# Sequence model kernel: bias matmuls in quadrants, a constant added on GpSimd, five weight buffers and a new order of products

## The diff under test

- The bias product of a pair of banks was two matmuls of 128 x 128 x 512. It becomes four of 64 x 64 x 512, one for each quadrant of the array; for odd heads the two sequences' rows are swapped in the stored sum, which takes two half additions on VectorE. A semaphore counts the four.
- Gradients, sums and the constant rows are stored by parity, so the strided views go; the constant rows are loaded so from DRAM.
- The constant row of the targets is no longer a fourth matmul of `project_targets`; GpSimd adds it to the stored targets (`shift_targets`), and VectorE waits for GpSimd there.
- The bias of the state projection moves from a one-row matmul into ScalarE's activations.
- Expert tiles use five weight buffers in place of three.
- On TensorE `query_bias` stands on its own ahead of the turned queries, the output products stand elsewhere, and in the last block three pieces change place; VectorE normalises the last block's third query chunk before the last weight update and not after it.

```diff
...
-        shift = sb("shift", [HALF + 1, NH * HD], F32R)
-        both = sb("both", [HALF + 1, P], F32R)
...
-        gb = got[:, 0].rearrange("p k d -> p (k d)")
-
+        gb = sb("gb", [P, NH * HD])
...
-        xp_b = xgT[0:1, 1, 0:96]
-        ones = xgT[0:1, 0, :]
+        xp_b = small[0:96, 378:379]
...
+        WBUF = 5
+
+        def wbuf(k):
+            n = k % WBUF
+            return wtile[:, n] if n < 3 else got[:, n - 1].rearrange("p (a k) d -> p a (k d)", a=2)
...
+            ring_pair("t", i, 3, r_act)
             if i == NBLK - 1:
                 ring.append((("fin", 0, 0), r_dve))
-            ring_pair("t", i, 3, r_act)
...
+        def heads_of(t):
+
+            return t.rearrange("p (h q d) -> p h q d", h=2, d=HD)
+
+        def half_of(t, b):
+
+            return t[64 * b:64 * b + 64, QD:2 * QD]
...
-            sp.dma_start(xp_b, a["xp_b"]).then_inc(ld_a, 16)
-            sp.dma_start(ones, a["ones"]).then_inc(ld_a, 16)
+            sp.dma_start(xp_b, a["xp_b"].rearrange("o n -> n o")).then_inc(ld_a, 16)
...
-            sp.dma_start(e_init[:, :], a["e_init"]).then_inc(ld_c, 16)
+            for p in range(2):
+                sp.dma_start(qd(e_init[:, p * QD:(p + 1) * QD]), heads(a["e_init"], p)).then_inc(ld_c, 16)
...
-            sp.dma_start(gg[:, :], a["gamma_row"].partition_broadcast(P)).then_inc(ld_c, 16)
-            sp.dma_start(gb[:, :], a["beta_row"].partition_broadcast(P)).then_inc(ld_c, 16)
+            for dst, name in ((gg, "gamma_row"), (gb, "beta_row")):
+                for p in range(2):
+                    sp.dma_start(qd(dst[:, p * QD:(p + 1) * QD]), heads(a[name].partition_broadcast(P), p))\
+                        .then_inc(ld_c, 16)
...
             def weights_in(k):
-                if k >= 3:
-                    sp.wait_ge(r_pe, ring_no["y", k - 3, 0] + 1)
+                if k >= WBUF:
+                    sp.wait_ge(r_pe, ring_no["y", k - WBUF, 0] + 1)
                 e = sp.value_load(tile_e[0:1, k:k + 1], min_val=0, max_val=EXP - 1)
...
-            step(pool.tensor_tensor(wk_f, wv_f, gg[:, :], ALU.mult))
+            step(pool.tensor_tensor(heads_of(wk_f), wv_f.rearrange("p (q h d) -> p h q d", h=2, d=HD), heads_of(gg[:, :]),
+                                    ALU.mult))
...
-            step(pool.tensor_copy(shift[:, :], gb[0:HALF + 1, :]))
-            step(pool.tensor_tensor(shift[HALF:HALF + 1, :], gb[HALF:HALF + 1, :], shift[HALF:HALF + 1, :], ALU.subtract))
-            step(pool.memset(zeros[0:HALF + 1, :], 0.0))
-            step(pool.memset(zeros[0:1, :], 1.0))
-            step(pool.memset(zeros[HALF:HALF + 1, :], 1.0))
-            step(pool.tensor_copy(both[:, :], zeros[0:HALF + 1, :]))
...
+            def shift_targets(i, c):
+                for p in range(2):
+                    t = ttok[:, c % 2, p * QD:(p + 1) * QD]
+                    pool.wait_ge(r_act, taken_no["t", i, (c, p)])
+                    pool.tensor_tensor(t, t, gb[:, p * QD:(p + 1) * QD], ALU.add).then_inc(z_tt.sem, 1)
...
                     rows(i, c)
+                    if c + 1 < NCH:
+                        shift_targets(i, c + 1)
+                    elif i + 1 < NBLK:
+                        shift_targets(i + 1, 0)
...
-                    pe.matmul(to, xp_w[:, k], hs[:, k], start=(k == 0), stop=False)
-                pe.matmul(to, xp_b, ones, start=False, stop=True).then_inc(a_xp.sem, 1)
+                    mm = pe.matmul(to, xp_w[:, k], hs[:, k], start=(k == 0), stop=(k == DC - 1))
+                mm.then_inc(a_xp.sem, 1)
...
             def project_targets(i, c):
                 for p in range(2):
                     to = free("t", i, (c, p))
-                    product(to, lambda s: xb_s[:, s, c * P:(c + 1) * P], lambda s: by_parity(wt[:, s], p), False)
-                    pe.matmul(to, both[:, :], by_parity(shift, p), start=False, stop=True).then_inc(r_pe, 1)
+                    product(to, lambda s: xb_s[:, s, c * P:(c + 1) * P],
+                            lambda s: wt[:, s, p * QD:(p + 1) * QD]).then_inc(r_pe, 1)
...
+            biased = {0: 0, 2: 0}
+
             def through(to, x, w, i, c, done, first):
 
 
                 if not first:
                     pe.wait_ge(r_dve, taken_no["w", i, (c if done is q_pe else c - 1, 1)])
+                pe.wait_ge(z_bias, 4 * (biased[0] + biased[2]))
...
-            def key_bias(i, c, p):
+            def bias(to, sums):
+                for p in range(2):
+                    for b in range(BPB):
+                        a = 1 - b if p else b
+                        pe.matmul(ps[64 * b:64 * b + 64, (to + p) * NB:(to + p + 1) * NB],
+                                  mats[64 * a:64 * a + 64, M_NEG * P + 64 * a:M_NEG * P + 64 * a + 64],
+                                  sums[64 * a:64 * a + 64, p * QD:(p + 1) * QD], start=True, stop=False,
+                                  skip_group_check=True).then_inc(z_bias, 1)
+                biased[to] += 1
+
+            def key_bias(i, c):
                 if c:
-                    pe.wait_ge(z_es.sem, z_es.at(i, 2 * c + p - 1))
+                    pe.wait_ge(z_es.sem, z_es.at(i, 2 * c))
                 else:
                     pe.wait_ge(z_xh.sem, z_xh.before(i, 2 * NCH))
-                pe.matmul(bank(p), mat(M_NEG), by_parity(esum if c else e_init, p), start=True, stop=False,
-                          skip_group_check=True)
...
-            def queries_through(i, c):
+            def query_bias(i, c):
                 pe.wait_ge(q_n.sem, q_n.at(i, 2 * c) if c else q_n.before(i, 2 * NCH))
                 if i == 0 and c == 0:
                     pe.wait_ge(b_ctc, 1)
+                pe.wait_ge(z_es.sem, z_es.at(i, 2 * c + 2))
+                bias(2, esum)
+
+            def queries_through(i, c):
                 if c == 0:
                     pe.wait_ge(r_act, taken_no["q", i, NQ - 1])
-                pe.wait_ge(z_es.sem, z_es.at(i, 2 * c + 2))
-                for p in range(2):
-                    pe.matmul(bank(2 + p), mat(M_NEG), by_parity(esum, p), start=True, stop=False,
-                              skip_group_check=True)
                 through(2, xqT, lambda r, b, q: wst[r, b, q * HD:(q + 1) * HD], i, c, q_pe, False)
 
             def updates(i, c):
@@ -911,8 +947,9 @@
...
+                            par = slice(p * QD + q * HD, p * QD + (q + 1) * HD)
                             mm = pe.matmul(to[b][64 * p:64 * p + 64, q * HD:(q + 1) * HD],
-                                           ktok[r, nat], eg[r, nat], start=True, stop=True,
+                                           ktok[r, nat], eg[r, par], start=True, stop=True,
...
             def to_next(i, c):
-                key_bias(i, c + 1, 0)
                 updates(i, c)
                 if i == 0 and c == 0:
                     shares_turned()
-                key_bias(i, c + 1, 1)
+                key_bias(i, c + 1)
                 keys_through(i, c + 1)
 
             for i in range(NBLK):
                 turn_keys(i, 0)
                 if i:
+                    project_out(i - 1)
+                    query_bias(i - 1, NCH - 1)
                     turn_queries(i - 1, 2)
-                tiles(steps_of(i, 0, 0, 1))
-                if i:
                     queries_through(i - 1, NCH - 1)
-                tiles(steps_of(i, 0, 1, 3))
+                tiles(steps_of(i, 0, 0, 3))
                 project_targets(i, 1)
                 if i == 0:
                     shared_up(0)
                     ranks()
                 tiles(steps_of(i, 0, 3, 9))
+                to_next(i, 0)
+
+                turn_keys(i, 1)
                 if i:
-                    project_out(i - 1)
-                to_next(i, 0)
-
-                turn_keys(i, 1)
+                    project_rest(i - 1, 0, 3)
+                query_bias(i, 0)
                 if i:
                     turn_queries(i - 1, 3)
                 tiles(steps_of(i, 1, 0, 1))
                 if i:
-                    project_rest(i - 1, 0, NCH)
+                    project_rest(i - 1, 3, NCH)
                 project_queries(i)
+                queries_through(i, 0)
                 tiles(steps_of(i, 1, 1, 9))
-                queries_through(i, 0)
                 project_targets(i, 2)
                 to_next(i, 1)
 
@@ -1022,34 +1059,35 @@
                 if i:
                     shared_up(i)
                 tiles(steps_of(i, 2, 0, 1))
+                query_bias(i, 1)
                 turn_queries(i, 0)
                 queries_through(i, 1)
                 tiles(steps_of(i, 2, 1, 4))
-                if i == NBLK - 1:
-                    routed_out(0)
                 project_targets(i, 3)
                 if i == NBLK - 1:
                     project_out(i)
+                    routed_out(0)
                 tiles(steps_of(i, 2, 4, 9))
                 to_next(i, 2)
 
                 turn_keys(i, 3)
+                tiles(steps_of(i, 3, 0, 1))
+                query_bias(i, 2)
```

(101 more changed lines are left out.)

## What the kernel has to compute

```python
# layer 1 (state part):  xp = h @ xp_w.T + xp_b ; a = exp(-exp(xp[:16])) ; b = silu(xp[16:]) * sum(h)
# layer 2, one chunk of 64 tokens of every head:
def step(carry, inp):
    W, bb = carry
    xq_c, xk_c, xv_c = inp
    eta = token_eta * lr / HD
    Z1 = xk_c @ W + bb
    x_hat = (Z1 - mean) / std
    grad_output = g * x_hat + be - (xv_c - xk_c)
    gxh = grad_output * g
    grad_x = (HD*gxh - gxh.sum(-1) - x_hat*(gxh*x_hat).sum(-1)) / (HD*std)
    Wn = W - (eta * xk_c).T @ grad_x
    bn = bb - (eta * grad_x).sum(-2)
    Zq = xq_c @ Wn + bn
    return (Wn, bn), xq_c + g * normalise(Zq) + be
# mixture: sigmoid gate, two experts per token, gelu(x @ w1[e] + b1[e]) @ w2[e] + b2[e], weighted; plus a shared expert
```

## Baseline

| what | value |
|---|---|
| time, median of 3 runs | 791.12 us (788.19 to 804.94) |
| profiled execution: its own time, and its span | 792.49 us, 790.4 us |
| TensorE matmul busy | 684.2 us, 87% |
| VectorE busy | 413.1 us, 52% |
| ScalarE busy | 306.2 us, 39% |
| GpSimd busy | 230.0 us, 29% |
| TensorE busy from 225 to 346 us (block 0 of layer 2) | 89.5 of 121 us, granted clock 0.79 |
| TensorE busy from 346 to 735 us (blocks 1 to 3) | 348.9 of 389 us, granted clock 0.94 to 0.97 |
| TensorE busy from 735 to 790 us (the end) | 34.9 of 55 us, granted clock 0.75 |
| chain that ended last | PE 74%, DVE 13%, ACT 4%, issue 3% |

### One profiled run, no edit

One profiled execution on the slowest core, in us unless ns is written; L12 is line 12 of the kernel. 1 busy time (PEld: TensorE's weight loads), 2 busy tenths in 40 slices (PEclk: granted clock), 3 DMA queues, 4 the chain that ended last, 5 costly groups with the idle time before them and its releaser, 6 DMA issues.

```text
span 790.4 us, 13167 instructions
## 1 busy us (share of the span) xinstructions
PE 684.2 (87%) x5295; PEld 446.3 (56%) x5295; DVE 413.1 (52%) x833; ACT 306.2 (39%) x607; POOL 230.0 (29%) x174
## 2 busy tenths in 40 slices
PE   4999999999999287889899888979997799898756
PEld 2446444444546165567667767765675675465635
DVE  0522423616132867985673827445482938666922
ACT  1352345353345222246424645532453452342303
POOL 0291000010001567851030332103030411846631
PEclk9996899999989769789999998988999999899868
DMA  8900000000000001052411323240114200101010
GB/s 292 347 1 13 2 0 13 1 0 14 0 14 2 20 29 39 24 174 85 134 41 41 95 94 109 80 150 13 54 48 155 88 8 15 35 9 54 1 41 27
DMA packets 34431, 46.64 MB, mean 59 GB/s; under 512 B 3371, under 2 KB 19395, under 8 KB 33988
## 3 DMA queue, kind: packets, MB, share of 16 engines
q1 hardware_dynamic: 32324, 41.61, 16.3%
q0 software_dynamic: 2048, 4.20, 1.9%
HBM read 36.30 MB, written 9.50 MB: 58 GB/s over the span
## 4 chain that ended last, share of the span: by engine, by line
PE 74%; DVE 13%; ACT 4%; issue 3%; another core or an unknown queue 2%; DMA 2%; POOL 1%; SPq 0%; ACTq 0%; DVEq 0%; POOLq 0%
PE ps L787 10%; PE ps L727 7%; PE ps L739 7%; PE ps L874 7%; PE ps L840 5%; PE ps L848 4%; PE ps L883 4%; PE ps L914 4%; PE ps L933 4%; PE ps L901 3%; PE ps L812 3%; PE ps L716 2%; PE ps L928 2%; PE ps L717 2%
## 5 line engine op out<-in xcount | busy, mean ns | idle before, releaser
L593 POOL TENSOR_TENSOR small<-small 128x8 f32<-128x8 f32 x32 | 52.7, 1661 | 212.0 <-DVE small L1492 212.0
L636 POOL TENSOR_TENSOR small<-small 128x8 f32<-128x8 f32 x32 | 51.9, 1638 | 66.5 <-DVE small L1484 66.5
L874 PEld LDWEIGHTS ps<-wst,work 64*64 64x64 f32 x1792 | 54.0, 143 | 30.2 <-issue 17.2
L549 POOL TENSOR_TENSOR small<-small 128x4 f32<-128x4 f32 x8 | 8.8, 1094 | 204.0 <-DVE small L1316 204.0
L840 PE MATMUL ps<-xgT,wtile 128*128 128x128 f32 x312 | 47.2, 300 | 22.8 <-issue 14.3
L1193 ACT ACTIVATE work<-ps,b1t 128x128 f32<-128x128 f32 x156 | 44.5, 368 | 49.8 <-PE ps L840 49.8
L874 PE MATMUL ps<-wst,work 64*64 64x64 f32 x1792 | 58.6, 231 | 6.0 <-DVE wst L1516 3.7
L727 PE MATMUL ps<-work,l 128*128 128x512 f32 x128 | 56.6, 595 | 0.0
L840 PEld LDWEIGHTS ps<-xgT,wtile 128*128 128x128 f32 x312 | 42.3, 210 | 25.1 <-issue 22.0
L739 PE MATMUL ps<-work,l 128*128 128x512 f32 x128 | 56.2, 593 | 0.0
L1166 ACT ACTIVATE sq<-ps 128x512 f32<-128x512 f32 x32 | 19.2, 598 | 93.3 <-PE ps L874 93.2
(11 more groups left out here) (220 smaller groups left out, 1344.7 us busy)
## 6 DMA issues: line engine op xcount, KB each, us to landing
wtile<-in_mw SPq DMA_DIRECT2D x78, 256.0 KB, 3.0
xs_dram<-ybuf SPq DMA_DIRECT2D x1, 2560.0 KB, 19.8
xg<-xs_dram SPq DMA_DIRECT2D x10, 256.0 KB, 3.9
ys_dram<-ybuf SPq DMA_DIRECT2D x10, 256.0 KB, 3.6
l<-in_h SPq DMA_DIRECT2D x2, 1024.0 KB, 7.0
x_sb<-in_xT SPq DMA_DIRECT2D x4, 256.0 KB, 4.5
x_dram<-x_sb SPq DMA_DIRECT2D x4, 256.0 KB, 2.4
acc<-x_dram SPq DMA_DIRECT2D x1, 1024.0 KB, 5.0
```

The costliest lines, as they stand in the source:

```text
L593: pool.tensor_tensor(small[:, 240 + 8 * p:248 + 8 * p], small[:, 224 + 8 * p:232 + 8 * p], small[:, 384:392], ALU.pow).then_inc(q_r.sem, 1)
L636: pool.tensor_tensor(small[:, 16 + 8 * p:24 + 8 * p], small[:, 8 * p:8 * p + 8], small[:, 384:392], ALU.pow).then_inc(z_r.sem, 1)
L874: mm = pe.matmul(ps[64 * b:64 * b + 64, at:at + HD], x[r, q, fr:fr + CH], w(r, b, q), start=False, stop=True, skip_group_check=True)
```

## On the chip

Run time went down by 7.6%.

The changed kernel takes 729.43 us (median of ten runs, 726.44 to 733.98); beside it the kernel before took 789.89 us. The ratio is 0.924 (95% interval 0.921 to 0.928): 7.6% faster, 60 us, where 740 (720 to 768) was forecast. The profiled execution's span is 728.7 us.

A forecast was written before the change was run, and what follows sets the result against it. The prediction took TensorE to bound most of the chain from 346 to 735 us, but not block 0 or the end. Gains of 62 us less 11 given back made 791 - 62 + 11 = 740 us, range 720 to 768.

The forecast's parts named there:

- the weight buffers: Expert tiles on TensorE: their weight waits, 14.3 and 6.5 us, should mostly go with two more buffers; 14 us counted.
- The quadrants: Query and key biases on TensorE: four quadrants run side by side, half of each bias goes, 34 us, 22 counted.
- The constant row: Target projection on TensorE: the constant-row matmuls, which hold 16.0 us, go; 12 us counted.
- What was given back: VectorE's extra half addition, GpSimd's two additions per chunk, and some chunks bound by the gradient chain: 11 us lost.
- The new order: Turned queries' 24.8 us wait for VectorE, 8.2 of it at the end: output products fill part, 6 us counted.
- The one-row matmul: State projection's bias matmul on TensorE: dropping it gives back about 3 of its 4.4 us.
- The end: End of the kernel: the bias of 3.62 us and the turn ahead of it run while weights are awaited, 5 us.

## Looking back

### Why the prediction was right, and which of its terms were not

The forecast was a sum of gains on TensorE's path, 62 us, most of them in blocks 1 to 3 of the second layer, less 11 us given back, so 740 us from 791. The time came out at 729.43 us, ratio 0.924 (0.921 to 0.928), inside the range. The main cause of the measured outcome is what was forecast, less work and fewer waits on TensorE: in those three blocks its busy time fell by 40 us and its idle time by 23 us, and the blocks got 63 us shorter. But the sum came as near as it did because terms were off on both sides, and that is luck. No run puts back the storage by parity; rows that it touches take the same time in both kernels (the target matmuls 438 and 437 ns in the mean).

**The largest single term was mis-sized: the weight buffers.** The tiles' waits for weights were 20.8 us, and the prediction counted 14. With three buffers put back into the changed kernel the three blocks took 37 us more and the kernel 767.24 us (30 us more by the ratios, 38 by the medians); five buffers alone on the kernel before took 29 us off the same blocks. Two things were missed. First, a wait in the stretch that TensorE bounds counts whole: idle time in these blocks rose by 25 us with three buffers, 23 us of it ahead of the tiles' first product, where ScalarE's copies also came late. Second, the matmuls behind a wait can be slower. Behind a wait of 2.03 us the granted clock fell from 1.00 to 0.50, and six matmuls took 2.91 us that take 1.64 us at 1.00 in the changed kernel, which has no such wait there; seven of the eight waits of over 2 us ahead of a tile were followed by such a stretch, and over the three blocks that was 12 us of longer matmuls for the same work. With five buffers alone on the kernel before, busy time fell by only 6 us and the mean clock stayed at 0.95, so this second part is not the same in every kernel. The Trainium skill describes the effect in "TensorE: Matmul & The Clock Gate", section "HAM oscillation — how this bites in real kernels": waits for DMA between bursts of matmuls lower the clock, so that the next burst starts slow. The trace agrees, with 0.50 behind the wait and 1.00 in the run without it, though the waits in that section's example are longer than this one.

**The quadrants were read rightly, their worth was too high.** The argument was that a through step already ran two 64 x 64 quadrants side by side, so four might, and half of each bias would go: 34 us in all, of which 22 were counted. Four do run side by side: at a granted clock of 1.00 a bias took 1.09 us and not 1.88 us as in the kernel before. But that saves 0.79 us, and not half of the 2.1 us that the prediction took from a mean which holds slower ones too (3.62 us at the end, at 0.50). All biases together held TensorE 46.9 us and not 71.3 us as before, 24 us less and not 34; in the three blocks it was 19 us less, where half of each would be 25. With the whole bias put back the three blocks were 13 us longer (743.86 us in all): TensorE's busy time rose by 17 us there, and its idle time fell by 4 us.

**The constant row was sized rightly, but it moved a cost to the start.** Taking the matmul away was counted as 12 us; putting it back cost 14 us in the three blocks (741.33 us in all). What the prediction did not see is where GpSimd's first addition was written: ahead of the last power step of layer 1 (a short operation on 128 x 4 values, which the last normalisation needs). That step and all behind it (the last normalisation, the first keys through the state) came later. With the two lines swapped the first squares of the keys started at 252.6 us and not 261.3 us, and the kernel took 718.82 us, 11 us less by the medians and 4 by the ratios. 5.0 of the 8.7 us are the power step's wait for GpSimd, 2.9 us are shorter matmuls behind it (the first take 1.02 us and not 2.07), and 0.8 us lie ahead of both.

**What was given back came from elsewhere.** The prediction's 11 us were meant for VectorE's half addition, for GpSimd's two additions per chunk and for chunks bound by the gradient. In the three blocks TensorE's updates wait 3.3 us for the gradient and 5.1 us put down to ScalarE's copy of the targets, which they don't in the kernel before; both are inside the 63 us. The loss that shows is the start, 8.4 us later than before; that it is near 11 is luck. One chunk shows a price of the additions that nobody counted. Where the addition on GpSimd ran beside VectorE's last steps of the gradient, both took longer: 4.26 us in place of 2.5 us for the addition, and 1.63 and 1.64 us in place of 0.68 us for two steps of VectorE, with the update's wait of 3.30 us behind them (from 604.5 to 607.8 us in the changed kernel's trace). With the constant back on TensorE these two steps of VectorE took 0.69 us each, and the same update waited 1.31 us.

**The new order was too low.** Filling the wait for normalised queries was counted as 6 us. The old order put back cost 16 us in the three blocks, and 3 us at the end (750.12 us in all). Its wait for normalised queries is 15.8 us, 12.0 of it in the three blocks, and through steps wait 3.6 us more for a bias that stands right ahead of them; other waits got shorter, so idle time in the three blocks rose by 9 us. Busy time rose by 8 us there (318.2 against 310.6 us), at a granted clock of 0.93 in place of 0.96.

**The one-row matmul gave back nothing; it was counted as 3 us.** The matmul went, but ScalarE's steps behind it got longer, and the state output still waits for them. Timeline of the changed kernel, and then of the kernel before:

```profile
59.68 0.68 ACT L1159 ACTIVATE work<-ps,small 16x512 f32<-16x512 f32 x1 [1.03 <-PE ps L779]
60.38 1.28 ACT L1160 ACT_TABLE_LOAD   x1
61.67 0.68 ACT L1160 ACTIVATE work<-ps,small 16x512 f32<-16x512 f32 x1
...
66.36 2.04 PE L791 MATMUL ps<-work,xgT 16*128 16x512 f32 x2 [3.28 <-DVE work L1487]
```

```profile
59.30 1.28 ACT L1119 ACT_TABLE_LOAD   x1
60.20 1.09 PE L756 MATMUL ps<-xgT 1*96 1x512 f32 x2
...
61.34 0.59 ACT L1119 ACTIVATE work<-ps 16x512 f32<-16x512 f32 x1 [0.75 <-PE ps L756]
...
66.63 1.63 PE L767 MATMUL ps<-work,xgT 16*128 16x512 f32 x2 [1.70 <-DVE work L1447]
```

Before, the exponential came first, so its table load ran while the product was still being made. In the change the plain copy with bias comes first, needs no load, and the load of 1.28 us stands between it and the exponential, on the path. The state output starts 0.27 us earlier and not 1.1; TensorE waits 3.28 us ahead of it in place of 1.70, and layer 1 ends 2.3 us later in these two traces. That last figure is no price, since layer 1 also differs between runs: with five buffers alone on the kernel before, whose layer 1 is the same, the second layer's first squares came 8.5 us earlier. This was read from the two traces; no run swapped the two activations. The Trainium skill, "ScalarE: Activation LUTs", section "What ACT_TABLE_LOAD costs", gives 1283 ns for a load, which is the load seen here, and a drain of some 1380 ns beside it, which these rows don't show: the load starts 0.02 us behind the activation ahead of it, and the next activation within 0.02 us of the load's end. The Trainium skill, same page, section "Table sets: the hidden batching unit", says that cheap functions are in every set, which fits the copy that needed no load.

**The end was about right.** 5 us were counted for running the bias and the turned queries while weights are awaited, and the end got 6.8 us shorter. Both now run inside VectorE's wait of 6.61 us in the last weight update. The old order put back cost 2.8 us of the 6.8; no run divides the rest.

**The terms overlap.** Put back one at a time, the four parts cost 37, 13, 14 and 16 us in the three blocks, 80 us together, while all of them with the rest of the change brought 63. The buffers show it: 29 us alone, 37 us beside the other parts. That a faster TensorE asks for weights sooner, so that what three buffers cost grows with the other gains, would explain this; it is argued and not shown, and two traces can differ by 5 us in these blocks without an edit. The split between the parts is therefore only good as "with the others in place".

**One wait stays open.** What ends VectorE's wait of some 6 us in the last update, in both kernels, isn't named by the trace. It ends 1.6 us behind the last row gather that GpSimd starts: at 707.11 us behind this row of the changed kernel, which ends at 705.53 us, and likewise in the kernel before (762.17 behind 760.57 us).

```profile
704.59 0.94 POOL L636 DMA_INDIRECT got<-ys_dram,pos  x1 [0.30 <-issue]
```

No run moves these gathers, so that they hold the wait is not shown.

### What to carry to other kernels

A wait in front of the engine that bounds a stretch can be worth its whole length there, and on TensorE the slower matmuls behind it as well (here 25 us of idle time and 12 us of slower matmuls for a listed wait of 23 us; in the kernel before 23 us and 6 us). When work moves to an idle engine, look at what stands behind it in that engine's list the first time: 2.5 us on GpSimd, one line too early, delayed the start of the second stage by some 8 us, 5 of them as a wait and 3 as slower matmuls behind it. And when a step is dropped, look at what the engine behind it did meanwhile: a table load hidden under a matmul comes into the open when the order of activations changes.

### What the runs showed of the hardware that was not expected

Behind seven of eight waits of TensorE between 2.03 and 2.84 us the granted clock was 0.50 in the next few us, and behind one of them six matmuls took 2.91 us and not 1.64 us. Four 64 x 64 x 512 matmuls in f32 on the four quadrants took 1.09 us in all, while two of 128 x 128 x 512 took 1.88 us in the kernel before, both at a granted clock of 1.00. An addition on GpSimd and VectorE's steps beside it both took longer in one chunk: 4.26 us in place of 2.5, and 1.63 in place of 0.68; with the addition gone, the two steps of VectorE took 0.69 us each.
